# The value cache's loads and stores in the key and value stage: issued by SyncE instead of ScalarE

### What does this kernel compute?

```python
k = einsum('bsd,ed->bse', x, Wk).reshape(32, 32, 8, 128)
v = einsum('bsd,ed->bse', x, Wv).reshape(32, 32, 8, 128)
k = rope(rmsnorm(k, k_norm_w), pos)
kc = k_cache[block_table]      # 64 pages x 32 positions x 8 heads x 128
vc = v_cache[block_table]
k_all, v_all = concatenate([kc, k]), concatenate([vc, v])
scores = where(valid, q @ k_all * SCALE, -1e30)
o = softmax(scores) @ v_all
```

### Which lines change?

The loads and stores of the chunks of the key and value stage leave ScalarE's program and go into SyncE's, in one order with the stores of the new values. SyncE issues the first three loads behind its loads of weight blocks 2 and 3; from then on it issues, at each step that has a chunk, the load of the chunk three ahead and the store of the chunk before. ScalarE keeps those of the last eight chunks.

```diff
+SPCHUNKS = KTILES + VTILES // 2
...
             vn = vn16_s.rearrange("l u t n -> u t l n")
-            for n in range(VTILES):
-                s0, m = n // TILES, n % TILES
-                sp.wait_ge(s_ve, n + 1)
-                sp.dma_start(vn[s0, P * m:P * m + P], vo16[n % 4]).then_inc(s_vst[n % 4], 16)
-                if n in (8, 10):
-                    load_weights(4 + (n - 8) // 2)
-                if n == 13:
-                    store_keys(0)
+            vrows = t["vc"].rearrange("a s g d -> (a s) (g d)")
+
+            def cache_load(c):
+                after(sp, s_vcl, c - LAND + 1)
+                r, n = cache_rows(c)
+                sp.dma_start(vland[c % LAND], vrows[r, n]).then_inc(s_land[c % LAND], 16)
+
+            def cache_store(c):
+                sp.wait_ge(s_vcl, c + 1)
+                r, n = cache_rows(c)
+                sp.dma_start(vc16_s[r, :, n], vcut[c % OUT16]).then_inc(s_vout[c % OUT16], 16)
+
+            sp.wait_ge(s_u, 3)
+            for c in range(3):
+                cache_load(c)
+            chunk = 0
+            for kind, n in KV_ORDER:
+                if kind == "k" or n % 2 == 0:
+                    cache_load(chunk + 3)
+                    if chunk >= 1:
+                        cache_store(chunk - 1)
+                    chunk += 1
+                if kind == "v":
+                    s0, m = n // TILES, n % TILES
+                    sp.wait_ge(s_ve, n + 1)
+                    sp.dma_start(vn[s0, P * m:P * m + P], vo16[n % 4]).then_inc(s_vst[n % 4], 16)
+                    if n in (8, 10):
+                        load_weights(4 + (n - 8) // 2)
+                    if n == 13:
+                        store_keys(0)
             store_keys(1)
...
                 act.activation(vcut[c % OUT16][:, 0, :], vland[c % LAND], ACT.Copy).then_inc(s_vch, 1)
-                if c + 3 < CHUNKS:
-                    cache_load(c + 3)
-                if c >= 1:
+                if c >= SPCHUNKS:
+                    if c + 3 < CHUNKS:
+                        cache_load(c + 3)
                     cache_store(c - 1)

-            act.wait_ge(s_u, 3)
-            for c in range(3):
-                cache_load(c)
```

### Where does the old version spend its time?

The page is one execution under the profiler, slowest core; times in us unless marked ns, Lnnn a source line. Parts: engine busy times, 40 slices in busy tenths (PEclk is TensorE's granted clock), DMA queues, the critical chain, the costliest instruction groups (busy, mean ns, idle before and its releaser), DMA issues.

```text
span 1291.2 us, 32917 instructions
## 1 busy us (share of the span) xinstructions
PE 1182.8 (92%) x9497; PEld 773.4 (60%) x9497; DVE 918.1 (71%) x1980; ACT 740.8 (57%) x1693; POOL 653.8 (51%) x1104
## 2 busy tenths in 40 slices
PE   0778898979899999799999999999999999999995
PEld 0444655434455555388888888888888884444442
DVE  4846585889878888788888888888888875242345
ACT  1225555445557765477777777777777774131223
POOL 3612003534458884677777777777777740000020
PEclk9968999989999999799999999999999999999997
DMA  6300001547867764677877777777777779744001
GB/s 139 124 1 1 1 0 65 180 132 237 285 204 216 223 188 115 157 193 200 226 205 212 208 210 209 210 211 211 211 211 209 210 219 284 207 119 133 1 1 66
DMA packets 152926, 207.55 MB, mean 161 GB/s; under 512 B 16545, under 2 KB 106913, under 8 KB 152610
## 3 DMA queue, kind: packets, MB, share of 16 engines
q1 hardware_dynamic: 133746, 180.86, 50.0%
q10 hardware_dynamic: 19120, 25.96, 6.5%
HBM read 154.33 MB, written 52.43 MB: 160 GB/s over the span
## 4 chain that ended last, share of the span: by engine, by line
PE 84%; DVE 6%; issue 3%; ACT 3%; ACTq 1%; POOL 1%; DMA 1%; POOLq 0%; DVEq 0%
PE psum L1729 15%; PE psum L1806 13%; PE psum L1835 13%; PE psum L1886 13%; PE psum L1820 9%; PE psum L1743 2%; PE psum L1838 2%; PE psum L1587 2%; PE psum L1632 2%; PE psum L1818 2%; DVE ab L1345 1%; PE psum L1626 1%; PE psum L1808 1%; PE psum L1606 1%; DVE condT L1185 1%
## 5 line engine op out<-in xcount | busy, mean ns | idle before, releaser
L1729 PE MATMUL psum<-w,x 128*128 128x512 f16 x1152 | 265.9, 383 | 7.6 <-issue 4.1
L1440 DVE CUSTOM_DVE_ANT_0 prob<-psum,mask,nrow 128x544 f32<-128x544 f32 x256 | 199.4, 779 | 89.4 <-PE psum L1808 86.6
L666 POOL TENSOR_SCALAR prob<-prob,ri 128x544 f32<-128x544 f32 x256 | 184.3, 720 | 108.2 <-DVE ri L1447 99.4
L1806 PE MATMUL psum<-kring,q 128*128 128x512 f16 x768 | 224.6, 383 | 5.1 <-DMA q<-q_s 2.9
L992 ACT ACTIVATE phi<-psum 128x512 f16<-128x512 f32 (+1 forms) x256 | 166.0, 649 | 105.5 <-PE psum L1820 105.4
L1835 PE MATMUL psum<-phi,vring 128*128 128x128 f16 x2048 | 206.7, 219 | 1.7 <-DVE plo L1453 1.7
L1453 DVE TENSOR_TENSOR plo<-psum,phi 128x512 f16<-128x512 f32 (+1 forms) x256 | 193.6, 757 | 13.0 <-ACT phi L992 5.0
L984 ACT ACTIVATE prob<-prob,mx 128x544 f32<-128x544 f32 x256 | 191.7, 749 | 13.2 <-DVE mx L1440 6.6
L631 POOL COPY kring<-KT 128x256 f32 x512 | 188.2, 399 | 14.3 <-issue 6.8
L1729 PEld LDWEIGHTS psum<-w,x 128*128 128x128 f16 x1152 | 113.4, 99 | 130.3 <-issue 14.2
L1835 PE MATMUL psum<-plo,vring 128*128 128x128 f16 x1024 | 184.7, 219 | 0.0
(11 more groups left out here) (280 smaller groups left out, 1965.2 us busy)
## 6 DMA issues: line engine op xcount, KB each, us to landing
vring<-vc_s SPq DMA_DIRECT2D x512, 128.0 KB, 3.1
q_s<-stage SPq DMA_DIRECT2D x16, 1024.0 KB, 5.6
o_s<-oring SPq DMA_DIRECT2D x32, 512.0 KB, 2.6
q<-q_s SPq DMA_DIRECT2D x31, 512.0 KB, 3.3
oland<-o_s SPq DMA_DIRECT2D x8, 1792.0 KB, 11.7
KT<-in_vc ACTq DMA_DIRECT2D x32, 256.0 KB, 3.1
vc_s<-KT ACTq DMA_DIRECT2D x32, 256.0 KB, 4.1
wland<-in_wqT SPq DMA_DIRECT2D x8, 1024.0 KB, 8.4
```

Source lines behind the costliest of these rows:

```text
L666: pool.tensor_scalar(prob[:, slot, :], prob[:, slot, :], ri[:, slot:slot + 1], PSCALE, ALU.mult, ALU.mult).then_inc(s_pn, 1)
L1440: dve.tensor_tensor_reduce(out=prob[:, slot, :], in0=score(k), in1=mask[:, k // 8 % 2, :], scale=nrow[:, k // 8 % 2, group(k):group(k) + 1 ...
L1729: mm = pe.matmul(out, lhsT=lhsT, rhs=rhs, start=(k == 0 and a + b == 0), stop=(k == KC - 1 and a == 1))
L1806: pe.matmul(s[:, 0:LC].rearrange("p (a c) -> p a c", c=S), lhsT=q, rhs=kring16[:, par, 0:NPP, l, S * g:S * g + S], start=m == 0, stop=m == 2)
```

### How fast was the old version?

| | us |
|---|---|
| time, median of 3 | 1293.53 (1293.5 to 1294.74) |
| the profiled execution's own time | 1292.95 |
| its span | 1291.2 |
| VectorE busy, of the span | 918.1 (71%) |
| TensorE busy, of the span | 1182.8 (92%) |
| ScalarE busy, of the span | 740.8 (57%) |
| load of a cache chunk, 256 KB, issue to landing | 3.1 |
| store of a cache chunk, 256 KB, issue to landing | 4.1 |

### Faster or slower?

Run time went up by 0.75%.

The change makes the kernel slower. The median goes from 1293.64 us (18 runs, 1289.06 to 1297.55) to 1303.46 us (18 runs, 1296.94 to 1308.3). The ratio of after to before is 1.0075, with a 95% interval of 1.0064 to 1.0087, so about 9.7 us are lost. The profiled execution of after took 1304.93 us at a span of 1303.1.

The account below looks back on a forecast made before the run. VectorE was taken to set the pace (busy 11.65 of 12 us). The opening's 4.75 us plus 1.75 for clock and queueing, less 1 us of gain, gave 5.5 us: 1293.5 + 5.5 = 1299 us, range 1295.5 to 1305.

Parts of the forecast that it names:

- The mechanism: Opening: SyncE's first cache loads stand behind weight block 3, which waits for VectorE's split of block 1; ScalarE waits in order.
- the squares of key tile 1: Opening, ScalarE: held behind the late chunk 0, they start about 9 us later.
- the landing: Opening: chunk 0, also queued behind the 1024 KB weight block, lands at 234 to 235 us.
- VectorE's rotation of key tile 1: Opening, VectorE: it moves from 227.88 to about 236 us, 8 us later.
- The rival: Opening: small load overtakes the block, lands at about 231.5; idle time swallows nearly all of 4 us; 1291 us. No separate chance.
- what idle time takes back: Opening: VectorE's idle times swallow 3.25 us of the 8, leaving 4.75 us on the path.
- the two idle times of VectorE: Opening: waits of 1.05 and 2.20 us ahead of VectorE's next pieces, expected to swallow 3.25 us of delay.
- clock and later queueing: About 1.75 us added: TensorE's longer idle stretch, and chunks queued behind weight blocks 4 and 5 and key stores.
- The 1 us of gain: Middle of the stage, two weight splits close together on ScalarE: taking DMA issues off it gains about 1 us.
- faster, same and slower: Whole kernel: chances 0.07 for faster by over 0.2%, 0.10 for within 0.2%, 0.83 for slower by over 0.2%.

### Why was the prediction right, and which terms were off?

**The main cause.** The kernel lost about 9.7 us (ratio 1.0075, 1.0064 to 1.0087) because the first three loads of the value cache were put behind SyncE's load of weight block 3. That load waits until VectorE has split block 1, at 229.14 us of the span after the change. ScalarE, which before had worked on chunk 0 at 224.76, then stood idle for 10.16 us in front of it, until 236.23, and with it everything that follows in its order. With those three loads alone moved, in the kernel before, the time was 1303.23 us; with them alone put back on ScalarE it was 1292.07 us; left with SyncE but issued ahead of that wait, 1292.7 us.

**The mechanism was forecast and held.** I had argued from program order that SyncE could not ask for chunk 0 before its load of weight block 3, at 228.03 in before, and that ScalarE's wait for it would hold the squares of key tile 1. SyncE asked at 229.64. That is 228.46 when the 1.18 us by which this execution ran late beforehand are taken off. I put the landing at 234 to 235; the high part that follows it started at 236.23, or 235.05 with the same 1.18 off. I put the squares of key tile 1 about 9 us later; they came 10.30 us later (16.18 instead of 5.88 us after the start of key tile 0). I said that VectorE's rotation of key tile 1 would move by 8 us; it moved by 8.62 (17.10 instead of 8.48).

**Waiting and queueing both count.** I took the landing as late for two reasons, the wait and the 1024 KB block ahead. With the chunks behind the same wait but ahead of the block, they were in use 4.36 us after issue instead of 6.59, TensorE's first turn came 2.67 us earlier, and the kernel took 1300.9 us. The queue was thus the smaller part, 2.67 us of the 6.77 by which the first turn was late. The rival that I had set against this, the small load overtaking the weight block and landing 3 us after its issue with nearly nothing lost, did not happen. Even ahead of the block the chunks left the kernel at 1300.9 us, so a load that comes late by the wait alone is not swallowed by idle time. The Trainium skill, page "DMA: Bandwidth & Descriptors", section "Queues, rings and completion order", states that each DMA engine consumes the descriptors of a ring in order, and that SyncE and ScalarE each own one ring on it. The trace agrees: the small loads that followed the block in SyncE's queue took 6.6 us to land, and with the block behind them 4.6 (medians of the loads in 229 to 236 us).

**The term that missed: what idle time takes back.** I subtracted 3.25 us, the two idle times of VectorE in before, and found 8 - 3.25 = 4.75 us for the opening. Measured were 9.20. That was the wrong slack. Those waits of VectorE were for tiles from TensorE, through ScalarE, so what mattered was TensorE's spare time before its first turn: VectorE had finished the tile at 232.15 and TensorE took it up at 234.97, 2.82 us. In before:

```profile
229.67 2.48 DVE L1345 TENSOR_SCALAR ab<-ab,kms 128x128 f32<-128x128 f32 x4
```

VectorE's scaling of the tile also took 3.39 us instead of 2.48; no run shows why. So the first turn was late by 8.62 + 0.91 - 2.82 = 6.71, against 6.77 measured. The two idle times were not used up either. They stand again behind the first turn after the change, as 0.96 and 2.20 us:

```profile
249.22 0.69 DVE L1375 SCALAR_TENSOR_TENSOR KT<-psum,KT 128x512 f16<-128x512 f32 x1 [0.96 <-ACT KT L899]
...
252.11 0.69 DVE L1349 TENSOR_TENSOR ab<-psum,tabs 128x512 f32<-128x512 f32 x1 [2.20 <-ACT vo L862]
```

**The second half of the same term: the clock after the wait.** TensorE had idled for 8.29 us. The 24 matmuls behind that wait took 7.30 us instead of 5.34, and the turn itself 1.12 instead of 0.60. These two make 2.48, and from the first to the second turn the distance grew by 2.43 (8.05 instead of 5.62), which brings the second turn to the 9.20. Each stretch with its granted clock (PE, PEld, DVE, ACT, POOL busy; clock; DMA share; GB/s), after the change:

```profile
228.00:236.00 8.00, 5.34 (x24) 2.26 (x24) 1.15 (x1) 0.00 (x0) 0.00 (x0) 1.00 0.70 248
236.00:242.00 6.00, 0.00 (x0) 0.00 (x0) 4.29 (x8) 4.10 (x16) 4.04 (x4) 0.63 0.32 111
242.00:248.00 6.00, 5.08 (x15) 2.42 (x16) 5.96 (x13) 1.11 (x2) 2.96 (x3) 0.52 0.65 219
248.00:260.00 12.00, 11.39 (x57) 5.50 (x56) 8.81 (x17) 6.00 (x19) 3.65 (x4) 1.00 0.40 125
```

At 242 to 248 us the grant is 0.52, close to the lower of the clock's two levels, 1.2 of 2.4 GHz; before it TensorE had stood idle from 234.63 to 242.92, and by 248 to 260 it is back at 1.00. Before the change the 24 matmuls ahead of the first turn took 7.03 us behind an idle stretch of 3.37, and there the grant was low too:

```profile
228.00:232.00 4.00, 3.89 (x11) 1.48 (x12) 3.96 (x9) 0.00 (x0) 3.35 (x3) 0.57 0.72 217
```

The Trainium skill, page "TensorE: Matmul & The Clock Gate", section "Part 1: The HAM clock gate", names these two levels and says that activity releases the slower one; the rows agree. I had given clock and later queueing 1.75 us together. The slow matmuls behind the long wait alone cost more, 2.48. But before had 1.69 us of slow clock in its own opening, and that is inside the 2.82 of spare time: with the three loads back on ScalarE the 24 matmuls took 5.34 us and TensorE's spare time was 1.14 (233.77 to 234.91). Against that kernel the first turn was late by 8.45 us. The 9.20 can so be read as 8.45 of delay, plus 2.43 of clock behind the wait, less the 1.68 that before had already paid. The clock's net share was then only about 0.75, and nearly the whole miss lies in the slack. The queueing behind weight blocks 4 and 5 and the key stores took nothing that can be seen, since with 24 loads and 23 stores left on SyncE the kernel was as fast as before or slightly faster (ratio 0.9983, 0.9967 to 0.9998).

**The 1 us of gain did not come where I put it.** I expected ScalarE's saved issues to pay where two weight splits stand close together on ScalarE. TensorE's idle time there ends 9.19 us after the start of the 24 matmuls ahead of it, before (265.15 to 274.34) and after (275.53 to 284.72). The chain of waits of before had named the issue of a store as one of its links there:

```profile
268.44 1.59 ACT w L757
270.02 0.04 issue
270.06 0.55 ACTq L861
270.61 0.06 ACT KT L866
```

but the timeline has ScalarE's pieces at the same distances without it: the first split begins 10.38 us later after the change (268.44, 278.82), and so does the next chunk's high part (270.24, 280.62). The issue (270.06 to 270.61) ran beside ScalarE's arithmetic: the 1.90 us of the split ended at 270.34, and the high part had begun at 270.24. A link of the chain that names an issue was worth nothing here, because the engine did not stand still in it.

**The sum.** 1299 was forecast and 1303.46 measured, inside the range of 1295.5 to 1305, with faster, same and slower at 0.07, 0.10 and 0.83. The direction and the late load behind the wait were right. What failed is the term for idle time: I took 3.25 us of VectorE's off the 8, and so put 4.75 us on the path where the opening lost 9.20. The expected 1 us of gain was not there either. The profiled executions differ by 11.9 us in span, 2.7 more than the opening. 1.18 of that lies ahead of it. Further on, stretches at a lower clock fell differently: 36 matmuls at the end of the stage took 7.93 us before, at a granted clock of 1.00, and 9.62 after, at 0.83. The kernel before varies by 8.5 us between its own runs, so one pair of executions says nothing on whether the change causes that rest.

### What carries over to other kernels?

Moving a DMA to another engine's program moves it behind that engine's waits. The first transfers of the pipeline had too little slack for that here, while the later ones, three chunks ahead, had enough. Look up which wait stands just ahead of the new place and at what time it ends, and put the prologue loads above it: three loads in the wrong place cost 9.7 us, and the other 24 loads and 23 stores cost nothing that was measured. When a delay is to be set against slack, take the slack of the engine whose work the chain passes next. Look whether part of that slack is itself a slow clock, and count what the engine loses in clock after it has stood still.

### What did the runs show of the hardware?

Issuing a DMA did not hold up ScalarE's arithmetic here. In the trace of before an issue of 0.55 us runs from 270.06 to 270.61. It begins inside the weight split (268.44 to 270.34), and the next piece of arithmetic begins at 270.24, while it is still under way. The same arithmetic kept its distances when the issues were gone. With 47 of the 50 issues off ScalarE the gain was at most 0.33% (ratio 0.9983, 0.9967 to 0.9998), and with all 50 off it was not measurable (0.9994, 0.9981 to 1.0008).

The same idle stretch of TensorE was not always followed by a slow one. In the six traces, one of each kernel, the 24 matmuls behind an idle stretch of 3.37 or 3.38 us took 7.03 us before, with three loads moved alone, and with the chunks ahead of the wait, but 5.34 us in the other three. Those other three are the ones in which the first key tile had itself waited 1.83 or 1.84 us for GpSimd's part of x. Where TensorE was the last to be ready for the first turn, that made a profiled opening 1.68 us longer or shorter (27.58 us before, 25.90 with the first three loads on ScalarE). Behind the long wait it made next to nothing (first turn after 22.47 and 22.34 us).
